# Reordered first expert, gates from Tanh, a shared layer norm and a tail by pairs in an LRU, attention and experts kernel

**Profiler page.** How to read it: one execution, slowest core, us unless ns; L and a number is a source line. 1 busy time by engine, 2 the same in 40 slices (tenths; PEclk the granted TensorE clock), 3 DMA queues, 4 the chain that set the end, 5 groups by cost and what they waited for, 6 DMA issues and landing times.

```text
span 150.7 us, 1835 instructions; the slowest of 8 cores (147.5 to 150.7 us)
## 1 busy us (share of the span) xinstructions
PE 119.3 (79%) x558; PEld 85.1 (56%) x558; DVE 102.2 (68%) x337; ACT 62.2 (41%) x135; POOL 58.2 (39%) x59
## 2 busy tenths in 40 slices
PE   0693999999999974737260499999999999999920
PEld 0332444444444733726140388899999799999910
DVE  1899998079989996858989779943242286403472
ACT  3014122730003139377711855466945357653300
POOL 6000008910000027290994099653726906640011
PEclk9997589999999999555555558999999999999995
DMA  4999999300000000000000000000000000200002
GB/s 92 197 329 296 323 335 351 143 0 0 0 0 4 0 0 2 0 0 0 2 0 0 0 0 4 0 0 0 7 0 0 0 2 4 70 0 0 0 0 70
DMA packets 4041, 8.41 MB, mean 56 GB/s; under 512 B 448, under 2 KB 1472, under 8 KB 3776
## 3 DMA queue, kind: packets, MB, share of 16 engines
q1 hardware_dynamic: 4032, 8.31, 17.7%
HBM read 7.78 MB, written 0.52 MB: 55 GB/s over the span
## 4 chain that ended last, share of the span: by engine, by line
PE 62%; DVE 14%; issue 9%; ACT 7%; POOL 3%; DMA 2%; POOLq 1%; DVEq 0%; ACTq 0%
PE sums L936 17%; PE rest L1038 14%; PE sums L1023 5%; PE rest L952 5%; PE sums L1024 4%; PE sums L1025 4%; PE sums L999 2%; PE rest L989 2%; DMA vecs<-vecs_dram 2%; PE rest L959 1%; PE sums L976 1%; DVE etmp L395 1%; PE rest L944 1%; DVE scores L574 1%; DVE xprev L614 1%
## 5 line engine op out<-in xcount | busy, mean ns | idle before, releaser
L1038 PEld LDWEIGHTS rest<-ew,xprev 128*128 128x128 f32 x240 | 28.8, 192 | 1.0
L1038 PE MATMUL rest<-ew,xprev 128*128 128x128 f32 x240 | 29.1, 275 | 0.0
L288 POOL TENSOR_TENSOR rs<-var_eps,minus_half 128x4 f32<-128x4 f32 x10 | 10.1, 1011 | 47.5 <-DVE var_eps L539 47.5
L936 PE MATMUL sums<-xprev,tableT 128*128 128x512 f32 x56 | 27.4, 638 | 0.0
L847 ACT ACTIVATE xprev<-sums 128x512 f32<-128x512 f32 x32 | 18.3, 612 | 9.8 <-PE sums L1025 9.3
L660 DVE SCALAR_TENSOR_TENSOR z<-rest,gates,z 128x128 f32<-128x128 f32 x28 | 8.0, 345 | 16.4 <-PE rest L1038 16.3
L936 PEld LDWEIGHTS sums<-xprev,tableT 128*128 128x128 f32 x56 | 11.1, 208 | 11.4 <-issue 11.4
L1023 PE MATMUL sums<-l_high,ew_low 128*128 128x512 f32 x32 | 14.7, 459 | 0.2 <-POOL l_low L320 0.2
L315 POOL TENSOR_TENSOR z<-z,post 128x512 f32<-128x512 f32 x8 | 10.2, 1277 | 8.2 <-ACT post L839 8.1
L1024 PE MATMUL sums<-l_low,ew_high 128*128 128x512 f32 x32 | 13.3, 414 | 0.0
L1025 PE MATMUL sums<-l_high,ew_high 128*128 128x512 f32 x32 | 13.0, 408 | 0.0
(11 more groups left out here) (163 smaller groups left out, 216.7 us busy)
## 6 DMA issues: line engine op xcount, KB each, us to landing
xprev<-xprev_dram SPq DMA_DIRECT2D x14, 256.0 KB, 9.1
ew<-ew_dram SPq DMA_DIRECT2D x2, 1024.0 KB, 15.1
xT<-xT_dram SPq DMA_DIRECT2D x2, 256.0 KB, 4.4
x_in<-x_dram SPq DMA_DIRECT2D x1, 512.0 KB, 9.8
out<-z SPq DMA_DIRECT2D x4, 128.0 KB, 1.8
mixw<-mixw_dram SPq DMA_DIRECT2D x1, 384.0 KB, 8.8
win<-win_dram SPq DMA_DIRECT2D x1, 192.0 KB, 7.9
attw<-attw_dram SPq DMA_DIRECT2D x1, 164.0 KB, 11.5
```

What stands on the lines that cost most here:

```text
L288: g.tensor_tensor(rs[:, n, half(q)], var[:, half(q)], minus_half[:], ALU.pow).then_inc(rstd_sem, 1)
L936: last = t.matmul(bank[q][part], tableT[:, j, part, :], xprev[:, q, j, :], start=(j == 0), stop=(j == NCH - 1))
L1038: last = t.matmul(moe_bank(q, e, n)[:, cols(n)], hT[:, q, e % 2, f, cols(n)], ew2[:, e, f, :], start=(f == 0), stop=(f == NF - 1))
```

**Starting point.**

| what | before |
|---|---|
| time, median of 3 runs | 152.52 us (151.62 to 152.6) |
| the profiled execution's own time | 152.51 us |
| its span on the slowest core (core 2) | 150.7 us |
| spans of the eight cores | 147.5 to 150.7 us |
| mean granted TensorE clock, core 2 | 0.861 |
| TensorE busy | 119.3 us (79% of the span) |
| VectorE busy | 102.2 us (68%) |
| ScalarE busy | 62.2 us (41%) |
| GpSimd busy | 58.2 us (39%) |
| chain that ended last, by engine | PE 62%; DVE 14%; issue 9%; ACT 7%; POOL 3% |

**Task.**

```python
proj_out = jnp.einsum('sbh,oh->sbo', attn, proj_weight)
hidden_after_attn = hidden_states + proj_out
ln2_out = _layernorm(hidden_after_attn, ln2_weight, ln2_bias)
x = ln2_out.reshape(-1, H)                       # H = 128
logits = jnp.einsum('th,eh->te', x, router_weight)
gate = jax.nn.softmax(logits, axis=-1)
top_probs, top_idx = jax.lax.top_k(gate, 2)
h_mid = gelu(jnp.einsum('th,ehf->etf', x, moe_w1))      # 8 experts, f = 256
expert_out = jnp.einsum('etf,efh->eth', h_mid, moe_w2)
weights = sum of top_probs where top_idx is the expert
out = hidden_after_attn + jnp.einsum('eth,et->th', expert_out, weights)
return _layernorm(x_in + out)
```

**Change tried.** In the attention of half 0 the four sums over values signal one by one. VectorE normalises two of half 0's four tiles (xh2), ScalarE the other two. ScalarE writes l2_high before l2T. TensorE does the first expert's passes that need only l2_high before those with l2_low, then the first product of expert 1, and then the router, which had stood ahead of all experts. The gates' exponential becomes a Tanh of half the argument on ScalarE, exp(x) = (1 + tanh(x/2)) / (1 - tanh(x/2)), with three more VectorE operations; half 1 had used a power on GpSimd. VectorE takes sums and products of half 1's attention ahead of the gates' steps of half 0. The output's layer norm has its statistics and its power by pairs of tiles. Buffers, declarations and signals that only follow from this are left out of the diff below.

```diff
# GpSimd
-            def exp_gates(q):
-                pool.wait_ge(lshift_done, q + 1)
-                g.tensor_tensor(rt[:, 0, half(q)], euler[:], rt[:, 0, half(q)], ALU.pow).then_inc(gexp_done, 1)
-            def rstd_out(q):
-                rstd(varD, rstdD, 4, var_eps[:, 3, :], q)
+            def rstd_out(q, pair):
+                t = pair_of(q, pair)
+                pool.wait_ge(varD, 2 * q + pair + 1)
+                g.tensor_tensor(rs[:, 4, t], var_eps[:, 3, t], minus_half[:, 0:2], ALU.pow).then_inc(rstdD, 1)
...
             split_l2(1)
-            exp_gates(1)
-            rstd_out(0)
+            rstd_out(0, 0)
+            rstd_out(0, 1)
             for e in range(ACT_E):
                 add_weighed(1, e)
-            rstd_out(1)
+            rstd_out(1, 0)
+            rstd_out(1, 1)
# VectorE
+            def stats_out(q, pair):
+                t = pair_of(q, pair)
+                for n in range(t.start, t.stop):
+                    last = v.bn_stats(st[:, 3, n, :], res[:, n, :])
+                link(last)
+                for n in range(t.start, t.stop):
+                    last = v.bn_aggr(moments[:, 3, n, :], st[:, 3, n, :])
+                link(last)
+                v.tensor_scalar(var_eps[:, 3, t], moments[:, 3, t, 1], EPS, None, ALU.add).then_inc(varD, 1)
...
+            def normalise_xh2():
+                dve.wait_ge(rstdC, 1)
+                for n in (0, 1):
+                    last = normalise_tile(xh2[:, 0, cols(n)], h2[:, 0, cols(n)], 2, 3, n)
+                last.then_inc(xh2_dve, 1)
...
-                dve.wait_ge(gexp_done, q + 1)
+                dve.wait_ge(tanh_done, q + 1)
+                link(v.tensor_scalar(one_less, half_tanh, -1.0, 1.0, ALU.mult, ALU.add))
+                link(v.reciprocal(one_less, one_less))
+                link(v.scalar_tensor_tensor(pr, half_tanh, 1.0, one_less, ALU.add, ALU.mult))
                 link(v.tensor_reduce(total, pr, AX.X, ALU.add))
...
                     dve.wait_ge(acc_done, ACC * (q + 1) - 1 + pair)
-                    for n in ts:
-                        last = v.bn_stats(st[:, 3, n, :], res[:, n, :])
-                link(last)
-                finish_stats(3, q, varD)
+                    stats_out(q, pair)
...
-            values_sums(0)
+            for s in (2, 3, 0, 1):
+                values_sum(0, s)
...
             scores_pool_sum(1, 2)
+            normalise_xh2()
             scores_shift(1)
             softmax(1)
+            values_products(1)
+            values_sum(1, 7)
             top_logit(0)
-            values_products(1)
+            values_sum(1, 4)
             gate(0)
-            values_sums(1)
+            values_sum(1, 5)
+            values_sum(1, 6)
             residual(1)
# ScalarE
                 act.wait_ge(l2_ps, q + 1)
+                a.activation(l2_high[:, q, :], bank[q][2], ACT.Identity, bias=vec("l2b"), scale=vec("l2w")).then_inc(l2_high_done, 1)
                 a.activation(l2T[:, q, :], bank[q][2], ACT.Identity, bias=vec("l2b"), scale=vec("l2w")).then_inc(l2T_done, 1)
-                a.activation(l2_high[:, q, :], bank[q][2], ACT.Identity, bias=vec("l2b"), scale=vec("l2w")).then_inc(l2_high_done, 1)
...
-                for n in tiles(q):
+                for n in (tiles(q) if q else (2, 3)):
                     last = normalise(xh2[:, q, cols(n)], h2[:, q, cols(n)], 3, 1, n)
...
-                a.activation(rt[:, 0, half(q)], rt[:, 0, half(q)], ACT.Exp).then_inc(gexp_done, 1)
+                a.activation(rt[:, 0, half(q)], rt[:, 0, half(q)], ACT.Tanh, scale=0.5).then_inc(tanh_done, 1)
...
-            exp_gates(0)
             preload(3, ACT.Gelu_apprx_tanh)
             gelu_expert(0, 0)
             gelu_expert(0, 1)
+            tanh_gates(0)
+            gelu_expert(0, 2)
             weigh(0, 0)
-            gelu_expert(0, 2)
             weigh(0, 1)
...
             gelu_expert(0, 7)
+            tanh_gates(1)
# TensorE
+            def first_in(q):
+                pe.wait_ge(l2_high_done, q + 1)
+                pe.wait_ge(ew1_low_done, 1)
+                for f in range(NF):
+                    wh, wl = weights_in(0, f)
+                    t.matmul(bank[q][f], wl, l2_high[:, q, :], start=True, stop=False)
+                    t.matmul(bank[q][f], wh, l2_high[:, q, :], start=False, stop=False)
+                pe.wait_ge(l2_low_done, q + 1)
+                for f in range(NF):
+                    wh, wl = weights_in(0, f)
+                    t.matmul(bank[q][f], wh, l2_low[:, q, :], start=False, stop=True).then_inc(h_ps, 1)
...
             transpose_xh2(0)
+            first_in(0)
+            expert_in(0, 1)
             route(0)
-            experts(0, 0, 3)
+            expert_out(0, 0)
+            experts(0, 1, 3)
...
             experts(0, 7, NE)
+            first_in(1)
             experts(1, 0, NE)
```

More of the change, by code:

```diff
@@ L69, in build @@
         zeros = sb("zeros", P, P)
-        euler = sb("euler", P, HALF, NE)
         quarter = sb("quarter", P, 1)
@@ L113, in build @@
         srec = sb("srec", P, NS, NH)
-        rt = sb("rt", P, 1, NS, NE)
+        rt = sb("rt", P, 3, NS, NE)
         rt1 = sb("rt1", P, 3, NS)
@@ L176, in build @@
         attT_ps, attT_done, proj_ps, h2_done = sem("attT_ps"), sem("attT_done"), sem("proj_ps"), sem("h2_done")
-        varC, rstdC, xh2_done = sem("varC"), sem("rstdC"), sem("xh2_done")
+        varC, rstdC, xh2_done, xh2_dve = sem("varC"), sem("rstdC"), sem("xh2_done"), sem("xh2_dve")
         l2_ps, l2T_done, l2_high_done, l2_low_done = sem("l2_ps"), sem("l2T_done"), sem("l2_high_done"), sem("l2_low_done")
-        logit_ps, lshift_done, gexp_done = sem("logit_ps"), sem("lshift_done"), sem("gexp_done")
+        logit_ps, lshift_done, tanh_done = sem("logit_ps"), sem("lshift_done"), sem("tanh_done")
         base_done, gates_done = sem("base_done"), sem("gates_done")
@@ L193, in half, with pair_of @@
             return slice(HALF * q, HALF * q + HALF)
+        def pair_of(q, pair):
+            return slice(HALF * q + 2 * pair, HALF * q + 2 * pair + 2)
         def cols(n):
@@ L267, in _ @@
             g.memset(minus_half[:], -0.5)
-            g.memset(euler[:], math.e)
             g.memset(scores[:], MASKED)
@@ L607, in values_products, with values_sum @@
                 last.then_inc(pv_dve, 1)
[L609 to L615, removed]
+            def values_sum(q, s):
+                if s in POOL_S[q]:
+                    dve.wait_ge(pv_pool, sum(map(len, POOL_S[:q])) + POOL_S[q].index(s) + 1)
+                else:
+                    dve.wait_ge(pv_dve, q + 1)
+                v.tensor_reduce(att[:, q, cols(s)], values(s), AX.X, ALU.add).then_inc(att_done, 1)
             def residual(q):
@@ L641, in per_tile @@
                     return a.unsqueeze(2).to_broadcast([P, HALF, NE])
-                pr = rt[:, 0, t]
+                half_tanh, one_less, pr = (rt[:, n, t] for n in range(3))
                 total, inv = (rt1[:, n, t] for n in (1, 2))
-                dve.wait_ge(gexp_done, q + 1)
+                dve.wait_ge(tanh_done, q + 1)
+                link(v.tensor_scalar(one_less, half_tanh, -1.0, 1.0, ALU.mult, ALU.add))
+                link(v.reciprocal(one_less, one_less))
+                link(v.scalar_tensor_tensor(pr, half_tanh, 1.0, one_less, ALU.add, ALU.mult))
                 link(v.tensor_reduce(total, pr, AX.X, ALU.add))
@@ L682, in accumulate_last @@
                     dve.wait_ge(acc_done, ACC * (q + 1) - 1 + pair)
-                    for n in ts:
-                        last = v.bn_stats(st[:, 3, n, :], res[:, n, :])
-                link(last)
-                finish_stats(3, q, varD)
+                    stats_out(q, pair)
             def normalise_out(q):
-                dve.wait_ge(rstdD, q + 1)
-                for n in tiles(q):
-                    last = normalise_tile(res[:, n, :], res[:, n, :], 3, 4, n)
-                    if n % 2:
-                        last.then_inc(y_done, 1)
+                for pair in range(2):
+                    dve.wait_ge(rstdD, 2 * q + pair + 1)
+                    t = pair_of(q, pair)
+                    for n in range(t.start, t.stop):
+                        last = normalise_tile(res[:, n, :], res[:, n, :], 3, 4, n)
+                    last.then_inc(y_done, 1)
             def mixer_biases():
@@ L822, in normalise_xh2, with tanh_gates @@
                 act.wait_ge(shiftC, q + 1)
-                for n in tiles(q):
+                for n in (tiles(q) if q else (2, 3)):
                     last = normalise(xh2[:, q, cols(n)], h2[:, q, cols(n)], 3, 1, n)
                 last.then_inc(xh2_done, 1)
-            def exp_gates(q):
+            def tanh_gates(q):
                 act.wait_ge(lshift_done, q + 1)
-                a.activation(rt[:, 0, half(q)], rt[:, 0, half(q)], ACT.Exp).then_inc(gexp_done, 1)
+                a.activation(rt[:, 0, half(q)], rt[:, 0, half(q)], ACT.Tanh, scale=0.5).then_inc(tanh_done, 1)
```

(14 more changed lines are left out.)

**Estimate beforehand.** The prediction took TensorE to bound the kernel from half 0's experts on, its work unchanged. Entry -0.2, gates +0.4, half 1's first expert +0.3 and tail -0.5 summed to 0.0, so 152.5 us, range 151.0 to 154.0.

**Outcome.** The edit cost 1.2% of the run time.

The changed kernel takes 154.34 us (median of 4 runs, 154.03 to 154.42) beside 152.56 us for the kernel before (4 runs, 151.62 to 152.75). The ratio is 1.0125, with a 95% interval of 1.0081 to 1.0169: it is slower. Some executions of every kernel here, the one before included, have cores that run for a long part at a clearly lower granted clock; they are left out, and cores and executions without this are called undisturbed.

What follows compares the result with a forecast made beforehand.

Steps and rivals of the forecast that it cites:

- TensorE sets the pace from the experts on: From half 0's experts onward, the chain of waits is nearly unbroken matmuls; only the two ends and the bubbles can give time.
- The first pass starts 1.7 us earlier: At half 0's first expert, passes need only the rounded part, ending near 86.4, so TensorE starts about 1.7 us earlier.
- the entry into the experts: Start of half 0's experts: a gain of 0.2 us, after the router in the stream and the last passes' waits.
- The gates come later: Half 0's gates follow a later router: first weighing near 98.5 instead of 96.16, holding expert 2's second product about 0.4 us.
- The gates' Tanh needs no table load of its own: Half 0's gates on ScalarE: Tanh was assumed to need no table load of its own; no time booked.
- The first expert of half 1: First gelu's input comes two passes (0.46 us) later, so the bubble of 0.43 us grows by about 0.3.
- The tail, by pairs of tiles: Output's layer norm: two tiles instead of four behind the last power, a gain of 0.5 us.
- The way to slower: Gates 2 us later still, VectorE's small operations stretching beside GpSimd's value products; weighing holds second and third experts: 154.5 us.

**Why the prediction was wrong.**

The forecast was 152.5 us and no change; the kernel takes 154.34 us, outside the range of 151.0 to 154.0.

**Main cause.** TensorE's clock rises about 4 us later, because the new order puts the router's narrow matmuls where the clock was about to rise. Times here are counted on each core from the start of the residual addition of the first half (half 0) on VectorE. The granted clock went from 0.5 to 1.0 (1.2 to 2.4 GHz) at 13.1 to 15.5 us before the change, and at 18.4 to 19.4 us after it on 14 of 16 cores in two profiled executions. Meanwhile the second product of expert 0 runs at the lower level: it takes 3.36 us from its start to the next product's, against 1.79 us on a core whose clock rose early. VectorE, which ends last, was done at 70.54 us before the change (median core) and at 73.11 us after it. The two cores whose clock rose early, at 14.8 us, ended at 71.47 us, the others at 72.9 to 73.5 us: 1.5 to 2.0 us for the clock. The other 0.9 us can be read on the early core of the first execution: 0.4 us up to expert 2's first product and 0.2 us from there to half 1's residual, 0.3 us from that residual to half 1's router and 0.5 us from there to TensorE's end, less 0.5 us in the tail.

**What keeps it low** is the narrow router in its new place. There TensorE stops for 0.42 us (waiting for the low part) and 0.26 us (for the gelu) among the first passes, then has 2.7 us of unbroken wide passes, and at 14.05 us come the router's eight matmuls of 8 columns. With the same order and the same waits, but the router's matmuls 128 columns wide, the clock rose at 14.0 to 16.4 us on all eight cores. That run changes the columns alone, so the waits by themselves don't hold the clock down and the narrow matmuls are needed for it. With the router put back ahead of the experts the clock rose at 12.9 to 15.4 us, and with both waits kept and the router one product later at 13.7 to 16.0 us, again on all eight cores.

Whether the waits are needed as well is not shown. With the first expert's passes in their old order there is no wait among them, and the clock rose at 13.1 to 15.6 us; but there the router starts later too, behind some 5 us of unbroken passes, and the clock had risen before it or rose at most 0.6 us into it. No run has the narrow router at 14.05 us without the waits. Why 2 of 16 cores rose early with the same instructions stays open too. In every other order the rise differs by more than 2 us between cores; the two early ones rose 0.8 to 1.0 us into the router, and none of the others before 18.4 us.

Point by point:

- *TensorE sets the pace from the experts on.* It does: 65% of the chain, and the loss at expert 2 reaches the end.
- *The first pass starts 1.7 us earlier and the entry into the experts gains 0.2 us in all.* This is the step that failed. The start came 2.2 us earlier, but expert 2's first product started 2.4 us later: a loss of 2.4 us in place of the gain. The prediction priced the router "0.9 us at the full clock and 1.8 at half" and took the clock's rise as given: it put at nothing what the new order does to the rise. Even with an early rise the entry lost 0.4 us (17.02 against 16.61 us after the residual, on the early core of the first execution).
- *The gates come later, the first weighing at 98.5 us, and hold expert 2's second product by 0.4 us.* They came later, by more than forecast: they were ready 20.5 us after the residual instead of 17.4, and the first weighing began at 21.2 us instead of 17.5, with 19.8 forecast. On the cores with the late clock that cost nothing: TensorE was as late and shows no wait for the weighing. A wait shows where the clock rises earliest: 0.51 us on one of four undisturbed cores with TensorE's whole order of before.
- *The gates' Tanh needs no table load of its own.* Right: four loads in the trace, as before.
- *The first expert of half 1 loses 0.3 us, on top of an idle time of 0.43 us.* Right in kind: from half 1's router to TensorE's end 30.76 us, against 30.34 us with the passes put back in their old order, so 0.4 us. The 0.43 us was the idle time of the weight loads; the matmul behind it showed no wait before the change, and 0.45 us after it.
- Not in the forecast: half 1's router starts 10.05 us after that half's residual instead of 9.77, and 10.07 with TensorE's old order. The change has ScalarE write the rounded part ahead of the router's input, which would do that; it wasn't isolated.
- *The tail, by pairs of tiles, gains 0.5 us.* Right: 4.44 us from TensorE's end to VectorE's became 3.97 us.
- *The way to slower, 154.5 us by gates another 2 us late.* The time came near by luck, as the mechanism wasn't this one: where the loss arose, TensorE waited for no gates.

With TensorE's whole order of before and everything else of the change, four undisturbed cores ended 70.63 us after the residual against 70.54 us before the change, and one undisturbed execution took 151.94 us beside 151.70 us. By that the loss lies in TensorE's order, and the rest about cancels; a single execution gives no interval, so the last 0.3% aren't settled. In time the fixes are less sharp than in the clock. With the router ahead of the experts again the ratio to the kernel before was 1.0071 (1.0027 to 1.0114), and with the passes in their old order 1.0042 (0.9992 to 1.0091). With the wide router it was 1.0125 (1.0053 to 1.0197), the same as the change's, though on its median core VectorE ended 1.4 us earlier than with the change.

The Trainium skill, page "TensorE: Matmul & The Clock Gate", Part 1, says that the array is throttled by default and that activity releases it. The traces agree: before the change the clock was at 0.5 when the first pass began, 9.5 us after the residual, and rose at 13.1 to 15.5 us. The Trainium skill, same page and part, puts the ramp's penalty at under 1% of a typical kernel's span; here a rise some 4 us later, in the middle of the kernel, cost 1.5 to 2.0 of some 152 us, or 1.0 to 1.3%, so the measurement decides.

**What to carry to other kernels.**

Before starting a TensorE stage earlier, look in the trace at where its clock rises, and at what lies between the start and that point. Here a start 2 us earlier, with short waits and then narrow matmuls before that point, came with a rise 4 us later and cost more than it gave. Narrow work that had filled a wait is first tried in that wait, or behind the point where the clock has risen. Both brought the early rise back here, though neither made this kernel faster than before (ratios 1.0071, and 1.0103 in two executions, unclear): put one product later, the router made the gates so late that TensorE waited 0.78 us for them.

**What the runs showed of the hardware.**

- Eight router matmuls of 128 columns took 1.91 us where those of 8 columns took 1.71 us, both at 1.2 GHz: 16 times the columns for 0.2 us. The narrow form saved little time, and in this place it went with the late clock.
- GpSimd's power took 0.72 us for 2 columns, 1.02 us for 4, and 5.45 us for 32 (half 1's gates before the change), so halving the tiles saved 0.3 us.
- Tanh ran behind the tanh form of gelu in 0.23 us with no table load between them. The Trainium skill, page "ScalarE: Activation LUTs", section "Table sets: the hidden batching unit", says that functions are loaded in sets; the trace agrees, with one load for both.
